# The first five tiles of a fused LoRA, attention and LoRA layer: V before K, weights converted by the loads

### What does this kernel compute?

```python
# x: (4, 4096, 2048) fp32; 16 heads of 128, window 1024
x = x + 0.5 * ffn(layernorm(x))
x = x + attention(layernorm(x))      # rotary q, k; softmax over the window; @ wo
x = x + 0.5 * ffn(layernorm(x))

def ffn(x):                          # 8 experts, top 2, LoRA rank 16, times 2
    probs = softmax(x @ gate_w.T)
    w, sel = top_k(probs, 2); w = w / w.sum()
    h = einsum('td,erd->ter', x, lora_A)
    return einsum('ter,te,eor->to', h, combine(w, sel), lora_B) * 2
```

### What was edited?

V comes before K in the first five tiles. Within the front of tile f the units (f-1, 0) and (f-1, 1) of V are placed, one whole and one in halves between sums, gate and transpose; the other 12 V units follow with sums, gates and `pe_c` of tiles 5 and 6 between them, then 20 K units, quarter by quarter. All 32 weight pieces are loaded on GpSimd's queue, which converts fp32 to bf16 on the way; the stages and `act_cast` are gone. ScalarE issues the first 20 V stores (eight buffers); SyncE issues the stores of `chT` and `unT` of the first tiles. x of tile 0 is loaded in quarters; x of tiles 2 to 4 lies in `w1`. The banks of the first units are 2 instead of 3, those of later ones 5 instead of 6; the gate is in bank 5 instead of 6.

```diff
-KFIRST = sorted(((t, q) for t in range(G) for q in range(4)), key=lambda u: (u[0] + u[1], u[0] == 0, u[0]))
+VFIRST = [(0, 0), (0, 1), (1, 0), (1, 1), (2, 0), (2, 1), (3, 0), (3, 1),
+          (0, 2), (1, 2), (2, 2), (3, 2), (4, 0), (4, 1), (4, 2), (0, 3), (1, 3), (2, 3), (3, 3), (4, 3)]
+VREST = VFIRST[2 * (G - 1):]
...
 def kv_bank(r):
-    return r % 3 if r < 4 * G else r % 6
+    return r % 2 if r < 4 * G else r % 5
...
 def pe_phase_a(e, K, R):
...
+    for f in range(G):
+        pe_ya(e, K, f, 0)
+        pe_ya(e, K, f, 1)
         if f + 1 < G:
             pe_tx(e, K, f + 1)
+        pe_ya(e, K, f, 2)
+        if f >= 1:
+            pe_v(e, K, R, f - 1, 0, 0, 8)
+        pe_ya(e, K, f, 3)
+        pe_gate_a(e, K, f + 1)
+        if f >= 1:
+            pe_v(e, K, R, f - 1, 0, 8, NCH)
+            pe_v(e, K, R, f - 1, 1, 0, 8)
+        pe_tu(e, K, R, f)
+        pe_c(e, K, f + 1, 5)
+        if f >= 1:
+            pe_v(e, K, R, f - 1, 1, 8, NCH)
+    for j, (t, qd) in enumerate(VREST):
...
+        pe_v(e, K, R, t, qd)
+    for qd in range(4):
+        for t in range(G):
             pe_k(e, K, R, t, qd)
...
 def dve_phase_a(e, K, R, own):
...
+    for f in range(G + 1):
+        for s in range(4):
+            dve_y(e, K, R, f, s)
+        dve_ln2_aggr(e, K, R, f)
+        dve_top_a(e, K, own, f + 1)
+        dve_ln2_apply(e, K, R, f)
+        dve_gates_rest(e, K, own, f + 1)
+        dve_ln1_stats(e, K, f + 2)
+        dve_ln1_apply(e, K, f + 2)
...
+def act_vf(e, K, R, t, qd):
+    r, o = v_unit(R, t, qd), v_order(R, t, qd)
+    if o >= 8:
+        vf_stored(e, K, o % 8, o // 8)
+    e.wait_ge(K.S.kv_mm, r + 1)
+    e.activation(K.vf_sb[o % 8], K.bank(kv_bank(r)), AF.Copy).then_inc(K.S.kv_ev, 1)
+    e.wait_ge(K.S.kv_ev, r + 1)
+    e.dma_start(out=K.vs[t][:, qd * 512:(qd + 1) * 512], in_=K.vf_sb[o % 8]).then_inc(K.sf_v[o % 8], 16)
...
+def load_wk(e, K, R, qd, g):
+    if (qd, g) in ((3, 0), (3, 2), (2, 2)):
+        e.wait_ge(K.S.ln_ap, ln2(R, {(3, 0): 2, (3, 2): 3, (2, 2): 4}[qd, g]))
+    o = qd * 8192 + g * 2048
+    e.dma_start(out=K.w1[:, o:o + 2048].rearrange("p (c w) -> p c w", c=4),
+                in_=K.wkd[g * 512:(g + 1) * 512, qd * 512:(qd + 1) * 512].rearrange(
+                    "(c p) w -> p c w", p=128)).then_inc(K.ld_wk[qd], 16)
...
 def pool_phase_a(e, K, R):
     S = K.S
+    e.wait_ge(S.ld_x1, 16)
+    for qd in range(4):
+        for g in range(4):
+            load_wv(e, K, qd, g)
     e.dma_start(out=K.c2_sb, in_=K.c2d[:]).then_inc(S.ld_tab, 16)
     e.dma_start(out=K.s2_sb, in_=K.s2d[:]).then_inc(S.ld_tab, 16)
+    for qd in range(4):
+        for g in range(4):
+            load_wk(e, K, R, qd, g)
+    for qd in range(4):
+        for t in range(G):
             pool_st_k(e, K, t, qd)
```

More of the change, by code:

```diff
@@ L98 @@
 SEMS = (
-    "ld_id", "ld_cst", "ld_tmp", "eps", "ld_tab", "ld_ga", "ld_bs", "ld_x0", "ld_x1", "ld_x2", "ld_x3", "ld_x4",
-    "ld_s0", "ld_s1", "ld_s2", "ld_s3", "cast_w", "ld_wv3", "ld_wq0", "ld_wq1", "ld_wq2",
+    "ld_id", "ld_cst", "ld_tmp", "eps", "ld_tab", "ld_ga", "ld_bs", "ld_x00", "ld_x01", "ld_x02", "ld_x0", "ld_x1", "ld_x2", "ld_x3", "ld_x4",
+    "lw_v00", "lw_v01", "lw_v02", "lw_v03", "lw_v10", "lw_v11", "lw_v12", "lw_v13",
+    "lw_v2", "lw_v3", "lw_k0", "lw_k1", "lw_k2", "lw_k3",
+    "ld_wq0", "ld_wq1", "ld_wq2",
     "cast_qa", "cast_qd", "cast_o", "ld_wo0", "ld_wo1", "ld_wo2", "ld_wo3",
@@ L106 @@
     "st_k0", "st_k1", "st_k2", "st_v0", "st_v1", "st_v2", "st_v3",
+    "sf_c", "sf_un0", "sf_un1", "sf_un2", "sf_un3", "sf_un4", "sf_v0", "sf_v1", "sf_v2", "sf_v3",
+    "sf_v4", "sf_v5", "sf_v6", "sf_v7",
     "st_c", "st_un0", "st_un1", "st_un2", "st_un3", "st_un4",
@@ L186, in __init__ @@
         self.kT = [v(22528 + 512 * j, 512) for j in range(3)]
-        self.xw = [self.w2[:, 4096 * j:4096 * j + 4096].bitcast(F32) for j in range(1, 4)]
-        self.stage = [self.w2[:, 16384 + 4096 * j:20480 + 4096 * j].bitcast(F32) for j in range(4)]
+        self.xw = [self.w1[:, o:o + 4096].bitcast(F32) for o in (24576, 28672, 20480)]
         self.pT = [v(PTW * j, PTW) for j in range(PTB)]
@@ L232, in __init__ @@
         self.ld_xw = (S.ld_x2, S.ld_x3, S.ld_x4)
-        self.ld_s = (S.ld_s0, S.ld_s1, S.ld_s2, S.ld_s3)
+        self.ld_wvp = ((S.lw_v00, S.lw_v01, S.lw_v02, S.lw_v03), (S.lw_v10, S.lw_v11, S.lw_v12, S.lw_v13))
+        self.ld_wv = (None, None, S.lw_v2, S.lw_v3)
+        self.ld_xq = (S.ld_x00, S.ld_x01, S.ld_x02, S.ld_x0)
+        self.ld_wk = (S.lw_k0, S.lw_k1, S.lw_k2, S.lw_k3)
         self.ld_wq = (S.ld_wq0, S.ld_wq1, S.ld_wq2)
@@ L241, in __init__ @@
         self.st_k = (S.st_k0, S.st_k1, S.st_k2)
+        self.sf_v = (S.sf_v0, S.sf_v1, S.sf_v2, S.sf_v3, S.sf_v4, S.sf_v5, S.sf_v6, S.sf_v7)
+        self.vf_sb = self.v_sb + self.k_sb
+        self.sf_un = (S.sf_un0, S.sf_un1, S.sf_un2, S.sf_un3, S.sf_un4)
         self.st_v = (S.st_v0, S.st_v1, S.st_v2, S.st_v3)
@@ L307, in last @@
         e.wait_ge(self.sem, self.n)
-KFIRST = sorted(((t, q) for t in range(G) for q in range(4)), key=lambda u: (u[0] + u[1], u[0] == 0, u[0]))
[L315 to L336, removed]
+VFIRST = [(0, 0), (0, 1), (1, 0), (1, 1), (2, 0), (2, 1), (3, 0), (3, 1),
+          (0, 2), (1, 2), (2, 2), (3, 2), (4, 0), (4, 1), (4, 2), (0, 3), (1, 3), (2, 3), (3, 3), (4, 3)]
+VREST = VFIRST[2 * (G - 1):]
 def v_unit(R, t, qd):
     if t < G:
-        return 4 * G + qd * G + t
+        return VFIRST.index((t, qd))
     if t < R.NT - 4:
@@ L350, in v_order @@
     if t < G:
-        return qd * G + t
+        return VFIRST.index((t, qd))
     if t < R.NT - 4:
@@ L354, in v_order, with k_order, k_unit @@
     return 4 * (R.NT - 4) + 4 * qd + (t - (R.NT - 4))
+def k_order(t, qd):
+    return qd * G + t if t < G else 4 * t + qd
+def k_unit(R, t, qd):
+    if t < G:
+        return 4 * G + qd * G + t
+    if t < R.NT - 4:
+        return 8 * t + qd
+    return 8 * (R.NT - 4) + 4 * (t - (R.NT - 4)) + qd
 def kv_bank(r):
-    return r % 3 if r < 4 * G else r % 6
+    return r % 2 if r < 4 * G else r % 5
 def count(n, d, k):
@@ L482, in p_landed, with v_first, vf_stored, v_stored @@
         e.wait_ge(sem, 16 * (k + 1))
+def v_first(R, t, qd):
+    return v_order(R, t, qd) % 8
+def vf_stored(e, K, b, n):
+    e.wait_ge(K.sf_v[b], 16 * n)
+def v_stored(e, K, d, n):
+    for b in (d, d + 4):
+        vf_stored(e, K, b, len(range(b, 4 * G, 8)))
+    if n > G:
+        e.wait_ge(K.st_v[d], 16 * (n - G))
+def un_stored(e, K, R, f):
+    if f < G:
+        e.wait_ge(K.sf_un[f], 16)
+    else:
+        e.wait_ge(K.st_un[f % G], 16 * len([j for j in range(max(R.OFF, G), f + 1) if j % G == f % G]))
+def c_stored(e, K, R, f):
+    first = max(G + 2 - R.OFF, 0)
+    n = f - R.OFF
+    if first:
+        e.wait_ge(K.S.sf_c, 16 * min(n, first))
+    if n > first:
+        e.wait_ge(K.S.st_c, 16 * (n - first))
 def o_left(e, K, quad):
@@ L519, in pe_gate_a @@
     if f >= 1:
-        e.wait_ge(S.y_add, 4 * f)
-    pe_gate(e, K, f, 6, K.xnT)
+        e.wait_ge(S.c_ev, f)
+    pe_gate(e, K, f, 5, K.xnT)
 def pe_t(e, K, n, src, ln):
@@ L551, in pe_ya, with pe_unit, pe_v @@
         e.wait_ge(S.c_ev, f + 1)
-    if s >= 2:
+    if 4 * f + s >= 2:
         e.wait_ge(S.y_add, 4 * f + s - 1)
     pe_y(e, K, s, 7 - s % 2)
-def pe_unit(e, K, r, t, qd, w):
+def pe_unit(e, K, r, t, qd, w, pieces, c0=0, c1=NCH):
     S = K.S
[L560 to L570, removed]
+    if c0 == 0:
+        if t < G:
+            e.wait_ge(S.x_ev, 4 * tu(t) + 4)
+        else:
+            e.wait_ge(S.t_un, 16 * (t - G + 1))
+        if 2 <= r < 4 * G:
+            e.wait_ge(S.kv_ev, r - 1)
+        if 4 * G <= r < 4 * G + 5:
+            e.wait_ge(S.kv_ev, 4 * G)
+            e.wait_ge(S.x_ev, 8 * G)
+        if r >= 4 * G + 5:
+            e.wait_ge(S.kv_ev, r - 4)
+    for c in range(c0, c1):
+        if pieces and c % 4 == 0:
+            e.wait_ge(pieces[c // 4], 16)
         i = e.matmul(K.bank(kv_bank(r)), K.unT[t % G][:, c * 128:(c + 1) * 128], K.w(w, qd, c),
                      start=(c == 0), stop=(c == NCH - 1))
-    i.then_inc(S.kv_mm, 1)
+    if c1 == NCH:
+        i.then_inc(S.kv_mm, 1)
 def pe_k(e, K, R, t, qd):
     if t == 0:
[L578 to L587, removed]
+        e.wait_ge(K.ld_wk[qd], 64)
+    pe_unit(e, K, k_unit(R, t, qd), t, qd, K.w1, ())
+def pe_v(e, K, R, t, qd, c0=0, c1=NCH):
+    if t == 0 and qd >= 2:
+        e.wait_ge(K.ld_wv[qd], 64)
+    pe_unit(e, K, v_unit(R, t, qd), t, qd, K.w2, K.ld_wvp[qd] if t == 0 and qd < 2 else (), c0, c1)
 def pe_phase_a(e, K, R):
@@ L594, in pe_phase_a @@
     pe_gate_a(e, K, 0)
[L595 to L613, removed]
+    pe_c(e, K, 0, 5)
@@ L614, in pe_phase_a @@
+    for f in range(G):
+        pe_ya(e, K, f, 0)
+        pe_ya(e, K, f, 1)
         if f + 1 < G:
             pe_tx(e, K, f + 1)
[L616 to L619, removed]
-            pe_k(e, K, R, t, qd)
[L621 to L639, removed]
+        pe_ya(e, K, f, 2)
[10 more added lines that the diff above has]
```

(299 more changed lines are left out.)

14 lines of the change are left out of this document (6 added, 8 removed).

### What does the profiler show before the change?

How to read it: one execution, slowest core, us unless ns; L and a number is a source line. 1 busy time by engine, 2 the same in 40 slices (tenths; PEclk the granted TensorE clock), 3 DMA queues, 4 the chain that set the end, 5 groups by cost and what they waited for, 6 DMA issues and landing times.

```text
span 1556.6 us, 37957 instructions; the slowest of 8 cores (1523.2 to 1556.6 us)
## 1 busy us (share of the span) xinstructions
PE 1402.9 (90%) x12372; PEld 876.1 (56%) x12372; DVE 940.2 (60%) x1870; ACT 705.9 (45%) x1448; POOL 400.1 (26%) x797
## 2 busy tenths in 40 slices
PE   2679698999999999999999999967999999999994
PEld 1334343444444444699998999843555555555552
DVE  5563333546646642256678888853567777777753
ACT  3564311212222113345566566663565655656541
POOL 0011202221222212111114445460111233433321
PEclk8689899999999999999999999987999999999996
DMA  9999936789999758758999999997899999999852
GB/s 266 310 262 221 191 90 157 154 180 168 191 148 198 179 151 289 249 119 165 177 180 189 173 190 177 178 252 178 174 192 208 208 196 198 203 199 206 179 147 84
DMA packets 454583, 294.76 MB, mean 189 GB/s; under 512 B 381904, under 2 KB 394448, under 8 KB 452080
## 3 DMA queue, kind: packets, MB, share of 16 engines
q1 hardware_dynamic: 400336, 160.84, 55.5%
q0 software_dynamic: 41376, 106.23, 26.2%
q10 hardware_dynamic: 12672, 25.17, 5.6%
HBM read 156.52 MB, written 65.60 MB: 143 GB/s over the span
## 4 chain that ended last, share of the span: by engine, by line
PE 67%; DMA 10%; issue 7%; ACT 6%; DVE 5%; SPq 3%; POOL 1%; ACTq 0%; DVEq 0%; POOLq 0%
PE ps_all L571 27%; PE ps_all L676 14%; PE ps_all L839 8%; PE ps_all L766 5%; PE ps_all L730 5%; DMA work<-work 5%; SPq L1962 2%; ACT work L1600 2%; DMA work<-xu 2%; PE ps_all L508 2%; DVE stat L950 1%; ACT work L1516 1%; PE ps_all L873 1%; DMA w<-wv 1%; DMA y<-work 1%
## 5 line engine op out<-in xcount | busy, mean ns | idle before, releaser
L571 PE MATMUL ps_all<-w,work 128*128 128x512 bf16 x2304 | 523.2, 386 | 5.6 <-ACT w L1389 1.9
L571 PEld LDWEIGHTS ps_all<-w,work 128*128 128x128 bf16 x2304 | 226.9, 99 | 285.0 <-issue 27.5
L1184 DVE TENSOR_REDUCE nm<-ps_all 128x1 f32<-128x1024 f32 (+7 forms) x288 | 292.6, 1017 | 123.9 <-PE ps_all L741 106.2
L1516 ACT ACTIVATE work<-ps_all,nm 128x1024 bf16<-128x1024 f32 (+7 forms) x226 | 216.8, 959 | 184.9 <-DVE nm L1184 168.8
L839 PE MATMUL ps_all<-w,work 128*128 128x512 bf16 x1152 | 280.1, 380 | 15.3 <-DMA work<-work 10.0
L676 PE MATMUL ps_all<-work,w 128*128 128x128 bf16 x4608 | 279.3, 219 | 1.3 <-ACT work L1357 1.3
L676 PEld LDWEIGHTS ps_all<-work,w 128*128 128x128 bf16 x4608 | 262.9, 98 | 9.3 <-issue 1.7
L839 PEld LDWEIGHTS ps_all<-w,work 128*128 128x128 bf16 x1152 | 105.7, 98 | 122.3 <-issue 22.8
L730 PE MATMUL ps_all<-w,work 128*128 128x512 bf16 (+3 forms) x520 | 139.1, 345 | 15.7 <-ACT work L1600 13.8
L950 DVE BATCH_NORM_STATS2 stat<-xu 128x6 f32<-128x512 f32 x192 | 128.6, 689 | 32.7 <-DMA xu<-x_ext 18.4
L1809 POOL TENSOR_TENSOR work<-work,mwt_sb 128x128 bf16<-128x128 bf16 x160 | 69.6, 435 | 285.6 <-DMA work<-work 229.8
(11 more groups left out here) (107 smaller groups left out, 1527.8 us busy)
## 6 DMA issues: line engine op xcount, KB each, us to landing
...
```

The source lines that it names most:

```text
L571: i = e.matmul(K.bank(kv_bank(r)), K.unT[t % G][:, c * 128:(c + 1) * 128], K.w(w, qd, c), start=(c == 0), stop=(c == NCH - 1))
L1184: e.reduce_max(K.nm[:, n % 4:n % 4 + 1], reg[:, 0:128 * len(kv)], axis=AX, negate=True).then_inc(S.a_max, 1)
L1516: e.activation(p[:, 0:w], K.ps[:, (n % 2) * 1024:(n % 2) * 1024 + w], AF.Exp, bias=K.nm[:, n % 4:n % 4 + 1], accum_out=K.sums[:, n % 16:n ...
```

### What were the times without the change?

| | before |
|---|---|
| median of 3 runs | 1573.52 us (1568.87 to 1731.48) |
| the profiled execution | 1558.19 us, its span 1556.6 us (core 2) |
| spans of the eight cores | 1523.2 to 1556.6 us |
| PE busy | 1402.9 us, 90% |
| DVE, ACT, POOL busy | 940.2, 705.9, 400.1 us |
| HBM read, written | 156.52 MB, 65.60 MB |
| chain that ended last | PE 67%, DMA 10%, issue 7%, ACT 6%, DVE 5% |
| DMA queue q10 (weights, from ScalarE) | 25.17 MB, 5.6% of 16 engines' span |

### Faster or slower?

Run time went up by 0.9%.

| | before | after |
|---|---|---|
| median of 20 runs each | 1571.99 us | 1584.08 us |
| ratio after to before, fast runs, 95% interval | | 1.009 (1.0066 to 1.0113) |
| the profiled execution, its span | 1558.19, 1556.6 us | 1581.98, 1580.4 us (core 4) |
| PE busy | 1402.9 us, 90% | 1403.8 us, 89% |
| ACT busy | 705.9 us | 653.0 us |

The kernel became about 0.9% slower, by some 14 us. The ratio leaves out executions in which a whole die ran at a lower clock; the medians hold them. ScalarE has lost 53 us of conversions, and TensorE does the same work; what is different is when it does it.

What follows compares the result with a forecast made beforehand. Early TensorE was held fed but not full, bound by a chain through VectorE, ScalarE's conversions and evictions, and transposes. Moving 261.18 us to 228 gains 33; the K run returns about 5; net 28 gives 1545 us, range 1522 to 1565.

Steps and rivals of the forecast that it cites:

- 24.7 us of TensorE's waits for the evictions: First 261 us: TensorE's transposes waited 24.7 us for ScalarE's evictions, between which ScalarE converted 24 weight pieces, 1913 ns each.
- A front stage would take 18 us: Front stages with V units: 14.0 us of TensorE work, an estimated 18 with waits for evictions and norms; first stage 12.
- the transposes of the fifth tile be done at 110 us: End of the front stages: near 22 + 12 + 4 x 18 = 106, with weights landing late 110.
- 84 us and 4 for late weights: Front stages from the first sum: 12 + 4 x 18, then late weights moving the end from 106 to 110.
- a transpose of 14.25 us under load: Time a transpose took under load before the change, used for the K run, with only three buffers behind it.
- 118 us of units, gates and sums: After the fifth tile's transposes: 32 units of 3.45 us and one more, with gates and sums 118 us.
- a point at 228 us: Point that stood at 261.18 us before, forecast at 228 after the change, a gain of 33 us.
- The run of 20 K units would give back 5 us: K units after the V units: their transposes and stores in one run return about 5 of the 33 us gained.
- The sums would begin at 22.00 us: Kernel start: the sums begin at 22.00 us, the starting point for adding up the front stages.
- Weights landing late would cost 4 us: Front stages: late weights move the end of the fifth tile's transposes from 106 to 110.
- It would end slower if a converting load cost twice a plain one: Weight loads: 1 MB converting pieces at 7 us bring the last K weights at 268, kernel about 1605 us; slower by over 2%: 0.07.
- the forecast's 3.5 us: Plain load of a 1 MB piece, from the page's 25.17 MB in 5.6% of the span.

### Why was the prediction wrong?

The forecast was 1545 us, 28 us less than before; measured were 1584.08 us, 0.9% more than before. The main cause is an order that the forecast did not follow through: TensorE works through its instructions in order, and the change puts the gate matmuls of tiles 5 and 6, which read a DMA transpose, ahead of V units and of tile 4's transposes. The two DMA transposes took 21.1 and 22.6 us beside the weight loads, TensorE stood still for 34.9 us, and its first work behind each wait ran at a granted clock of 0.50: a V unit took 5.49 us there against 3.62 us later. With these gates and the steps that hang on them put later, and all loads as they were, the wait was 0.4 us and the kernel took 1541.45 us, a ratio to before of 0.9826 (0.972 to 0.9933). With the K loads held back instead, the transposes took 11.2 us, the wait was 13.6 us, and the kernel took 1555.3 us, ratio 0.9932 (0.9882 to 0.9983).

In the Trainium skill, "PSUM — Partial Sum Buffer", section "Engine vs sequencer instructions", says that matmuls start and complete in program order. By that rule a ready V unit can't pass a gate that waits, and the trace agrees: no matmul runs in the 18.43 us ahead of the gate at 120.69 us.

Point by point:

- ScalarE's conversions, and 24.7 us of TensorE's waits for the evictions between them, would go: right. TensorE's wait for those evictions fell to 2.0 us, and ScalarE's busy time from 705.9 to 653.0 us.
- A front stage would take 18 us, and the transposes of the fifth tile be done at 110 us. The failed step is this sum: it counted a stage from TensorE's busy times (32 unit matmuls, the transposes, the sums and 1.3 us for the gate) and gave the last stage the same 18 us, as if its gate read what TensorE and ScalarE had made. The gate in that stage belongs to tile 5, the first whose operand is transposed by a transfer. With the gates later those transposes were done at 107.6 us; in the changed kernel at 129.4 us. That 107.6 lies so near 110 is in part luck: from the first sum to there it took 78.6 us, 9.5 of them a wait for a V weight, where the forecast had 84 us and 4 for late weights, so its stages were too long by about as much as its start was too early and its weights too cheap. The prediction had a transpose of 14.25 us under load in its hand and charged it to the K run alone.
- Behind that would lie 118 us of units, gates and sums, up to a point at 228 us that stood at 261.18 us before (the transpose of the gates of tile 7): the same failure once more, for the gate of the next tile stands in this stretch, and waited 16.4 us. The point came at 273.0 us in the changed kernel, and at 232.5 us with the two gates later. So the sum was 45 us short, and moving the two gates gave back 40.5 us of it: 34.5 us of waits, and most of the rest at the low clock behind them (an estimated 5.4 us, from the times of two gates and two units there and later).
- The run of 20 K units would give back 5 us: wrong, it gave back nothing. The 20 units took 69.24 us, 3.46 each; the weight loads had ended by then, and a transpose of 128x512 took 2.5 us in the median.
- The sums would begin at 22.00 us, as before: missed by 7.6 us on the slowest core, where they began at 29.60 (at 25.70 to 28.84 on the other even cores). x of tile 0 now comes in quarters; its last quarter was there at 18.5 us, where the whole tile had landed at 6.2 us, and in one load it lands at 7.7 us. Some 250 us later this is worth 1.7 to 5.3 us, by the gate of tile 8 on three cores. What it is worth in the whole time is open: the kernel that had x of tile 0 in one load and the K loads held back took 1574.69 us in the median, with two cores of the profiled execution at a clock of 0.81.
- Weights landing late would cost 4 us: TensorE waited 10.2 us for a V weight on the slowest core, 0.7 to 10.8 us on the others.
- It would end slower if a converting load cost twice a plain one: that is not how it ended slower. From 30 to 100 us the converting queue moved 7.61 MB as bf16 in 79.2% of that time; a piece of 512 KB is then 3.8 us. Read in the same way, 12.62 MB in 59.0% of that time, a plain piece of 1 MB took 3.4 us before; the forecast's 3.5 us is 3.6 us when the whole span is taken.

The gate of tile 8 makes a common milestone: it stood at 287.8 us before, at 300.3 in the changed kernel, at 259.7 with the gates later, at 275.8 with the K loads held back (start of its matmuls). The differences to before, +12.5, -28.1 and -12.0 us, are close to those by the ratios of the whole time, +14, -27 and -11 us. These are the slowest cores; the means of the four even cores give +17, -24 and -7 us. So nearly all is decided in the first 300 us, and some 27 us (11 to 44 by the interval of the ratio), close to the 28 that were forecast, lie in the design once its two early gates no longer stop TensorE.
